# Keys made ahead of the maximum, score rows read in place, and node sums moved behind the chunks, in a two-layer graph kernel

**Profile.** One profiled execution on the slowest core, in us unless ns is written; L12 is line 12 of the kernel. 1 busy time (PEld: TensorE's weight loads), 2 busy tenths in 40 slices (PEclk: granted clock), 3 DMA queues, 4 the chain that ended last, 5 costly groups with the idle time before them and its releaser, 6 DMA issues.

```text
span 395.8 us, 8586 instructions
## 1 busy us (share of the span) xinstructions
PE 382.2 (97%) x3334; PEld 303.9 (77%) x3334; DVE 226.0 (57%) x731; ACT 205.7 (52%) x445; POOL 74.9 (19%) x141
## 2 busy tenths in 40 slices
PE   3899999999999999999999999999999999999996
PEld 2798888988988988988988988987544554554596
DVE  5767889897777777777777777775210310110112
ACT  4779998677668667668667668652110000000000
POOL 4953100038051060021131130020242000000000
PEclk9999999999999999999999999999999999999999
DMA  7999999003999969502859855000099992000000
GB/s 239 99 109 106 107 108 108 9 3 104 124 107 107 107 66 107 50 1 27 79 56 77 80 54 53 0 1 0 3 103 107 125 125 46 27 19 10 27 28 28
DMA packets 15127, 27.05 MB, mean 68 GB/s; under 512 B 1920, under 2 KB 2816, under 8 KB 14976
## 3 DMA queue, kind: packets, MB, share of 16 engines
q0 software_dynamic: 11792, 22.30, 55.4%
q1 hardware_dynamic: 3024, 4.39, 3.2%
q10 hardware_dynamic: 288, 0.07, 0.1%
HBM read 87.56 MB, written 2.11 MB: 227 GB/s over the span
## 4 chain that ended last, share of the span: by engine, by line
PE 86%; ACT 9%; POOL 2%; DVE 1%; DMA 1%; issue 0%; SPq 0%
PE aux L956 28%; PE acc L872 25%; PE aux L875 19%; ACT XAB L416 5%; PE acc L880 4%; PE acc L878 3%; ACT key L381 3%; PE acc L939 2%; PE aux L913 2%; DMA x<-x_dram 1%; PE aux L788 1%; PE aux L907 1%; POOL rs L267 1%; ACT M L355 1%; POOL M L272 1%; PE aux L818 1%
## 5 line engine op out<-in xcount | busy, mean ns | idle before, releaser
L872 PE MATMUL acc<-XAB,pos 128*128 128x258 f16 x1008 | 225.1, 273 | 1.4 <-DVE neg L608 1.4
L875 PE MATMUL aux<-XAB,neg 128*128 128x258 f16 x672 | 151.0, 272 | 0.0
L381 ACT ACTIVATE key<-s_now,bsj 128x512 fp8e4<-128x512 f32 x192 | 123.6, 710 | 31.5 <-DVE neg L608 30.2
L872 PEld LDWEIGHTS acc<-XAB,pos 128*128 128x128 fp8e4 x1008 | 98.3, 98 | 11.5 <-DVE neg L608 2.1
L956 PE MATMUL aux<-M,h 128*128 128x512 fp8e4 x384 | 84.2, 379 | 0.0
L880 PE MATMUL acc<-XAB,neg 128*128 128x129 f16 x336 | 74.9, 223 | 0.0
L878 PE MATMUL acc<-XAB,neg 128*128 128x129 f16 x336 | 73.7, 219 | 0.0
L875 PEld LDWEIGHTS aux<-XAB,neg 128*128 128x128 fp8e4 x672 | 65.4, 97 | 8.0
L956 PEld LDWEIGHTS aux<-M,h 128*128 128x128 f16 x384 | 37.5, 98 | 43.5
L601 DVE TENSOR_TENSOR pos<-M,key 128x512 uint32<-128x512 uint32 x64 | 44.2, 691 | 43.9 <-PE acc L880 29.0
L769 DVE TENSOR_TENSOR tt<-acc,b 128x128 f32<-128x128 f32 x32 | 7.2, 284 | 90.6 <-PE acc L939 90.6
(11 more groups left out here) (105 smaller groups left out, 311.8 us busy)
## 6 DMA issues: line engine op xcount, KB each, us to landing
M<-adj_dram POOLq DMA_DIRECT2D x64, 256.0 KB, 11.1
XAB<-adj_dram POOLq DMA_DIRECT2D x16, 256.0 KB, 19.7
x<-x_dram SPq DMA_DIRECT2D x8, 256.0 KB, 4.7
out_dram<-x SPq DMA_DIRECT2D x7, 256.0 KB, 2.0
s_row<-s_dram POOLq DMA_DIRECT2D x1, 1280.0 KB, 7.0
out_dram<-x SPq DMA_DIRECT2D x1, 128.0 KB, 1.8
out_dram<-x SPq DMA_DIRECT2D x2, 64.0 KB, 1.5
w<-w_dram ACTq DMA_DIRECT2D x1, 64.0 KB, 4.1
```

The lines of the kernel that those rows point to most:

```text
L381: last = a(key[:, o + k * IG:o + (k + 1) * IG].bitcast(F8), s_now[:, :], ACT.Relu, bias=bsj[:, j:j + 1], scale=BIG, saturate=False)
L872: mm(acc[b][:, 0:2 * W], dp, XA[:, j, :, :].rearrange("p k w -> p (k w)"), start=first, stop=end, skip_group_check=True)
L875: last = mm(aux[b][:, 0:2 * W], dn, XB[:, j, :, :].rearrange("p k w -> p (k w)"), start=first, stop=end, skip_group_check=True)
```

**Old kernel.**

| | before |
|---|---|
| median of 3 runs | 397.81 us |
| the profiled execution's own time | 397.56 us |
| its span in the trace | 395.8 us |
| PE busy | 382.2 us (97%) |
| DVE busy | 226.0 us (57%) |
| ACT busy | 205.7 us (52%) |
| POOL busy | 74.9 us (19%) |
| PE's share of the chain that ended last | 86% |
| ACT's share of it | 9% |
| granted TensorE clock, mean | 1.0 of full speed |

**Computes.**

```python
# x: (4096, 128) f32; adj: (4096, 4096) int32, 1 with probability 0.0039
def attention(x, adj, W, a):
    h = x @ W.T
    s_i, s_j = h @ a[:128], h @ a[128:]
    e = leaky_relu(s_i[:, None] + s_j[None, :], negative_slope=0.2)
    att = softmax(where(adj > 0, e, -9e15), axis=1)
    return att @ h

def layer1(adj, x, W, b):
    return relu((adj * adj) @ x @ W + b)

h = maximum(layernorm(x), 0)
x = x + attention(h, adj, W0, a)
h = maximum(layernorm(x), 0)
x = x + layer1(adj, h, W1, b1)
```

**Modification.** ScalarE's keys read `s_row` instead of a copy of the group's row in `s_now`, which is gone. All three keys of chunk 0 and two of the three of chunk 1 are made before ScalarE waits for the maximum; for this `bsj` and `nsj` of the first eight node tiles are made early (`sj_early`), from scores that are taken group by group out of PSUM. On GpSimd the deviations of the first two quarters stand ahead of the first load of the adjacency matrix, and most loads stand behind all the deviations. TensorE sums 2 node tiles before the maximum is spread, 8 before row 1, and 3 behind each of chunks 1 to 6 and 4 behind chunk 7. VectorE copies their sum within group 1 instead of ahead of it.

```diff
--- before.py
+++ after.py
@@ -68,7 +68,7 @@
 HB = NJ // XH
 NT = 3
 KACT = 3
-SUMS = (8, 16, 24)
+SUMS = (2, 10, 13, 16, 19, 22, 25, 28, 32)
 LATE = (NJ - NT * NB) // 4
 PAIRED = NB - 1
 BIG = 2.0 ** 90
@@ -108,7 +108,6 @@
         pos = sb("pos", [P, 2 * CH], U8)
         neg = sb("neg", [P, 2 * CH], U8)
         s_row = sb("s_row", [P, N], F32)
-        s_now = sb("s_now", [P, IG], F32)
         XAB = sb("XAB", [P, 2 * NJ * 2 * W], F16)
         XA = XAB[:, 0:NJ * 2 * W].rearrange("p (j k w) -> p j k w", k=2, w=W)
         XB = XAB[:, NJ * 2 * W:].rearrange("p (j k w) -> p j k w", k=2, w=W)
@@ -201,8 +200,8 @@
 
         e_steps, e_made = sems("e_steps e_made")
 
-        row_now, act_keys, keys_made, pos_made, neg_made = sems(
-            "row_now act_keys keys_made pos_made neg_made")
+        cols_read, sj_early, act_keys, keys_made, pos_made, neg_made = sems(
+            "cols_read sj_early act_keys keys_made pos_made neg_made")
 
         block_summed, u_high, v_high, u_low, u_made, u_joined = sems(
             "block_summed u_high v_high u_low u_made u_joined")
@@ -306,11 +305,15 @@
                 e_step(p.tensor_scalar(d, d, 1.0, 0.0, ALU.mult, ALU.min))
 
             early = NT * NB
-            for q in range(XQ):
-                x_deviations(q)
-                load_adj(0, (2 * q, 2 * q + 1))
+            x_deviations(0)
+            x_deviations(1)
+            load_adj(0, (0,))
+            x_deviations(2)
+            load_adj(0, (1,))
+            x_deviations(3)
             pool.wait_ge(x_devs, XQ)
             p.tensor_scalar(rsc[:, :], rs[:, :], SC, 0.0, ALU.mult, ALU.add).then_inc(rsc_made, 1)
+            load_adj(0, range(2, NCH))
             pool.wait_ge(less_max, 1)
             pool.wait_ge(si_made, 2)
             e_args(0, early)
@@ -364,23 +367,16 @@
                     act.wait_ge(si_turned, 1)
                     a(s_turned[0:NB, :], aux[0][0:NB, 0:P], ACT.Copy).then_inc(s_turned_made, 1)
 
-            def row_for_keys(g):
-                act.wait_ge(act_keys, g * NCH)
-                a(s_now[:, :], s_row[:, ds(g * IG, IG)], ACT.Copy).then_inc(row_now, 1)
-
-            def keys_free(g, c, t):
-                if c == 0:
-                    act.wait_ge(row_now, g + 1)
-                if not (isinstance(t, int) and t < 2):
+            def keys(g, c, first=0, end=KACT):
+                t, o = g * NCH + c, (c % 2) * CH
+                if t >= 2:
                     act.wait_ge(neg_made, t - 1)
-
-            def keys(c, n=KACT):
-                o = (c % 2) * CH
-                for k in range(n):
+                for k in range(first, end):
                     j = c * CJ + k
-                    last = a(key[:, o + k * IG:o + (k + 1) * IG].bitcast(F8), s_now[:, :], ACT.Relu,
-                             bias=bsj[:, j:j + 1], scale=BIG, saturate=False)
-                last.then_inc(act_keys, 1)
+                    last = a(key[:, o + k * IG:o + (k + 1) * IG].bitcast(F8), s_row[:, g * IG:(g + 1) * IG],
+                             ACT.Relu, bias=bsj[:, j:j + 1], scale=BIG, saturate=False)
+                if end == KACT:
+                    last.then_inc(act_keys, 1)
 
             def high_part(g, b):
                 act.wait_ge(block_summed, g * (NCH * NB) + ((NCH - 1) * NB + b + 1))
@@ -419,10 +415,10 @@
 
             act.wait_ge(row_summed, 1)
             a(s_row[:, 0:IG], aux[0][:, :], ACT.Copy).then_inc(row_made, 1)
-            a(s_now[:, :], aux[0][:, :], ACT.Copy).then_inc(row_now, 1)
-            act.wait_ge(sj_made, 2)
-            keys_free(0, 0, 0)
-            keys(0)
+            act.wait_ge(row_made, 1)
+            act.wait_ge(sj_early, 2)
+            keys(0, 0)
+            keys(0, 1, end=2)
             act.wait_ge(less_max, 1)
             a(Fs[:, 0:NJ], et[:, 0:NJ], ACT.Exp).then_inc(f_made, 1)
             a(Fs[:, NJ:], et[:, 0:NJ], ACT.Exp, scale=0.2).then_inc(f_made, 1)
@@ -434,11 +430,14 @@
             act.wait_ge(si_turned, 2)
             a(s_turned[:, :], aux[0][0:early, 0:P], ACT.Copy).then_inc(s_turned_made, 1)
             high_of_f(1)
+            keys(0, 1, first=2)
             for c in range(NCH - 1):
                 high_of_f(2 * c + 2)
                 high_of_f(2 * c + 3)
-                keys_free(0, c + 1, c + 1)
-                keys(c + 1)
+                if c:
+                    if c == 1:
+                        act.wait_ge(sj_made, 2)
+                    keys(0, c + 1)
                 if c < NT - 1:
                     act.wait_ge(row_summed, c + 2)
                     a(s_row[:, (c + 1) * IG:(c + 2) * IG], aux[1 - c][:, :], ACT.Copy).then_inc(row_made, 1)
@@ -446,19 +445,13 @@
             made_e(0, early)
             act.wait_ge(e_made, 1)
 
-            def next_group(g):
-                row_for_keys(g)
-                keys_free(g, 0, g * NCH)
-                keys(0)
-
             def group(g):
-                keys_free(g, 1, g * NCH + 1)
-                keys(1)
+                keys(g, 0)
+                keys(g, 1)
                 for b in range(NB):
                     high_part(g - 1, b)
                 for c in range(2, NCH):
-                    keys_free(g, c, g * NCH + c)
-                    keys(c)
+                    keys(g, c)
                     if c == 4:
                         turned(g - 1)
                     if c == 6:
@@ -471,7 +464,6 @@
                     made_e(early, NJ)
                     act.wait_ge(e_made, 2)
                     act.wait_ge(row_here, 16)
-                next_group(g)
                 group(g)
             for b in range(NB):
                 high_part(NG - 1, b)
@@ -532,6 +524,13 @@
             cols = aux[1][:, 0:2 * NT * NB].rearrange("p (j k) -> p j k", k=2)
             sj = s_cols[:, NJ:2 * NJ]
             early = NT * NB
+            s_cols2 = s_cols[:, :].rearrange("p (k j) -> p j k", k=2)
+
+            def scores_of(g):
+                r = slice(g * NB, (g + 1) * NB)
+                return dv.tensor_tensor(s_cols2[:, r, :], cols[:, r, :],
+                                        rs[:, r].unsqueeze(2).to_broadcast([P, NB, 2]), ALU.mult)
+
             statistics(0)
 
             dve.wait_ge(a_here, 16)
@@ -542,15 +541,20 @@
             turned_x(1)
             dve.wait_ge(cols_summed, 1)
             dve.wait_ge(x_devs, 1)
-            dv.tensor_tensor(s_cols[:, 0:NB], cols[:, 0:NB, 0], rs[:, 0:NB], ALU.mult).then_inc(si_made, 1)
+            scores_of(0).then_inc(si_made, 1)
             statistics(3)
             turned_x(2)
+            dve.wait_ge(cols_summed, 2)
+            scores_of(1).then_inc(cols_read, 1)
+            dve.wait_ge(cols_read, 1)
+            dv.tensor_scalar(bsj[:, 0:2 * NB], sj[:, 0:2 * NB], BIG, None, ALU.mult).then_inc(sj_early, 1)
+            dv.tensor_scalar(nsj[:, 0:2 * NB], sj[:, 0:2 * NB], -1.0, None, ALU.mult).then_inc(sj_early, 1)
             dve.wait_ge(wa_made, 1)
             for g in range(NT, NG):
                 scores(g)
             dve.wait_ge(cols_summed, NT)
             dve.wait_ge(x_devs, XQ)
-            step(dv.tensor_tensor(sj[:, 0:early], cols[:, :, 1], rs[:, 0:early], ALU.mult))
+            scores_of(2).then_inc(si_made, 1)
             dve.wait_ge(scores_made, NG - NT)
             step(dv.tensor_tensor(sj[:, early:], sj_raw[:, early:], rs[:, early:], ALU.mult))
             settle()
@@ -558,9 +562,8 @@
             step(dv.reduce_max(smx[:, :], sj, AX_X))
             settle()
             dv.tensor_scalar(tt[:, 0:P], ident[:, :], smx[:, 0:1], None, ALU.mult).then_inc(smax_made, 1)
-            dv.tensor_scalar(bsj[:, :], sj, BIG, None, ALU.mult).then_inc(sj_made, 1)
-            dv.tensor_scalar(nsj[:, :], sj, -1.0, None, ALU.mult).then_inc(sj_made, 1)
-            dv.tensor_tensor(s_cols[:, NB:early], cols[:, NB:, 0], rs[:, NB:early], ALU.mult).then_inc(si_made, 1)
+            dv.tensor_scalar(bsj[:, 2 * NB:], sj[:, 2 * NB:], BIG, None, ALU.mult).then_inc(sj_made, 1)
+            dv.tensor_scalar(nsj[:, 2 * NB:], sj[:, 2 * NB:], -1.0, None, ALU.mult).then_inc(sj_made, 1)
 
             def keys(g, c, t, n=KACT, end=CJ):
                 o = (c % 2) * CH
@@ -678,7 +681,7 @@
                 last.then_inc(h2_made, 1)
 
             dve.wait_ge(row_made, 1)
-            dve.wait_ge(sj_made, 2)
+            dve.wait_ge(sj_early, 2)
             keys(0, 0, 0)
             dve.wait_ge(smax_spread, 1)
             step(dv.reduce_max(S[:, :], aux[2][:, 0:P], AX_X))
@@ -707,9 +710,6 @@
             dve.wait_ge(row_made, NT)
             keys(1, 0, NCH)
 
-            dve.wait_ge(lone_summed, 1)
-            dv.tensor_copy(lone[:, 0:F], aux[3][:, 0:F]).then_inc(lone_made, 1)
-
             def group(g, late=False):
                 t = g * NCH
                 paired = not (isinstance(g, int) and g == 1)
@@ -719,6 +719,10 @@
                 gather(g - 1, [1], paired)
                 gather(g - 1, [2, 3], paired)
                 split(g, 1, t + 1, late)
+                if not paired:
```

(12 more changed lines are left out.)

**Outcome.** Run time went down by 0.54%.

The changed kernel takes 395.05 us (median of 8 runs, 394.67 to 396.92), the kernel before 397.70 us (median of 8, 397.14 to 398.11). The ratio is 0.9946 (95% interval 0.9933 to 0.9960). The runs of the changed kernel fall into two clusters, five at 394.67 to 395.22 us and three at 396.42 to 396.92 us; the profiled execution (396.51 us, span 394.6 us) is of the upper one, so it shows 1.05 us of gain against 397.56 us where the medians show 2.65 us.

What follows compares the result with a forecast made beforehand. A start-up chain to about 61 us, then TensorE, was taken as the bound. Gains of 3.6 and 1.9 us ahead of the first chunk, partly given back in TensorE-bound chunks, left 2.8 us: 395.0 us, range 393.7 to 396.6 us.

Steps and rivals of the forecast that it cites:

- the exponentials: ScalarE, after the maximum: start near 21.3 instead of 24.97 us, 3.6 us earlier, as the maximum no longer waits behind eight node sums.
- only the end of group 0 matters: TensorE, busy without notable gaps from about 61 us: only a shift of when it finishes group 0 changes the time.
- ScalarE's last pass over x: Start-up, waiting for GpSimd: with deviations issued before adjacency loads, it begins about 2 us earlier, near 15.1 us.
- The first chunk: TensorE, group 0: moves from 30.16 to about 24.7 us; chunk 1 follows 4.85 us later plus some 0.4 us waiting, 29.9 us.
- The seven chunks with 22 node sums: TensorE becomes group 0's bound: chunks 25.5 us, sums 6.4 us; group 0 ends near 61.8 instead of 64.6 us.
- The gain of 1.9 us from sums no longer standing ahead of the first chunk: TensorE, between row 1 and the first chunk: eight node sums removed from there, making the first chunk another 1.9 us earlier.
- The way to a slower time: Maximum stays late: TensorE starts about 28.3 us, group 0 ends near 65 us, 398.2 us; chances: within 0.2% 0.04, slower 0.03.
- the later copies: Copies into s_now that fall away later: on an engine that isn't the bound, so they give nothing.

**Why the forecast was right in its sum and wrong in where it came from.**

The changed kernel takes 395.05 us against 397.70 us. The main cause of the gain lies on ScalarE and GpSimd, ahead of and in group 0: with all node sums where they had been, and the rest of the change kept, the kernel took 394.66 us. What is left of the change so carries the whole gain, and the moved node sums brought nothing. Two of its parts were put back one at a time. Putting two loads of the adjacency matrix back behind each quarter of x alone gave 396.41 us, 1.36 us slower: GpSimd then issues loads while ScalarE waits for its next bias, and the exponentials begin at 23.25 instead of 21.75 us. Putting ScalarE's keys of chunk 1 back behind the maximum alone gave 396.38 us, 1.33 us slower. The two add up to 2.69 us, and the whole gain is 2.65 us. That they add is argued and not shown, since no run has both put back. The sizes are rough as well, because the changed kernel's median comes from two clusters of runs, 394.67 to 395.22 us and 396.42 to 396.92 us: by the means the gain is 2.11 us (397.63 to 395.52 us) and the two parts cost 0.89 and 0.88 us.

Point by point:

- That only the end of group 0 matters was right. From the first paired matmul of group 1 to the end, eight profiles show 332.81 to 332.95 us.
- ScalarE's last pass over x was forecast near 15.1 us and began at 14.95 us; the exponentials were forecast at 21.3 us and began at 21.75 us, against 24.97 us before.
- The first chunk was forecast at 24.7 us and chunk 1 at 29.9 us. This step failed. In the profiled run they began at 26.68 and 32.84 us, because TensorE was at half speed: the sixteen matmuls of the node sums behind the maximum took 3.62 us (2.29 us before), row 1 2.07 us (1.15), the first part of the first chunk 3.26 us (1.95). The forecast took all durations from the stretch at full speed and moved them to an earlier time, at which the engine was not there yet. With eleven otherwise useless matmuls at the start the sums still took 3.62 us, but the row and the first chunk took 1.18 and 1.96 us, chunk 1 began at 30.00 us, and the kernel took 394.17 us.
- The seven chunks with 22 node sums were forecast at 31.9 us and took 30.8 us (32.84 to 63.62 us). The matmuls were right (3.62 us a chunk against 3.64 us); the sums were put at 6.4 us and took 5.3 us (six times 0.72 us and 0.95 us), since the 0.66 us for two tiles that they were sized by held the drain of the last one.
- The gain of 1.9 us from sums no longer standing ahead of the first chunk is in the sum, and the runs don't bear it out. Those sums have to be made in group 0 anyway; placed late, they make TensorE the bound at 4.35 us a chunk, while without them the chunks follow every 4.17 to 4.18 us. Leaving the 22 late sums out gave only 1.85 us, since ScalarE and VectorE are close behind.
- The way to a slower time, a maximum that comes late, was priced at 398.2 us. With eight instead of two tiles ahead of the maximum and the rest left late, the kernel took 398.17 us, but by another mechanism than named: the exponentials were only 1.7 us later (23.47 us) and a further loss came from the clock.

The total was met, 395.0 forecast against 395.05 us, because errors cancelled: by the 332.9 us from the begin of group 1 to the end, the median stands for a group 1 that begins near 62.2 us, where 61.8 us was forecast. The chunk starts that were missed by up to 2.9 us were partly paid by the sums, 1.1 us, and partly, as it seems, by runs in which the clock rose earlier: a run of the same instructions up to chunk 1 reached it at 30.85 us instead of 32.84 us. The forecast named neither, so that it met the total to 0.05 us is luck.

That this is the clock is shown where the profile records it. With the matmuls added at the start, the granted clock was 0.50 (1.2 GHz) from 15 to 20 us, and the node sums, at 20.5 to 24.1 us and still beside 0.50, took the same 3.62 us as in the changed kernel. In the changed kernel's own rows the granted clock reads 1.00 throughout, even where matmuls take nearly twice their time; there durations are the better witness. The Trainium skill, "TensorE: Matmul & The Clock Gate", section "What's actually happening", states that the engine's default is the slow level and that activity releases it. By that rule, the traces agree in direction: the slow stretch stands at the start, with the added matmuls the first four matmuls behind them took 0.82 instead of 1.22 us, and TensorE fell back after a stretch in which it was busy for 2.68 of 5 us. But the release can come late: in the changed kernel TensorE was busy for 9.55 us from 10 to 20 us, and its matmuls still ran at half speed up to about 29 us. The same page, section "Seeing it yourself", warns that the recorded clock events are not to be trusted alone, and the 1.00 beside 3.62 us agrees.

With eight tiles ahead of the maximum and two behind it, most runs took about 1.5 us more than the profiled one, and the granted clocks of its runs give a reason: three runs at 396.81 to 396.93 us have a mean granted clock of 0.996, seven at 397.68 to 398.70 us one of 0.991, which is an estimated 3.2 and 7.1 us at half speed. The other two, 397.94 and 398.02 us at 1.000, are not explained by it.

What stays open: what of the half-speed loss falls on each run of the changed kernel, as only one execution of each kernel was profiled and the clock's record shows nothing there; why the release came as late as 29 us in it; and what the keys of chunk 0 made early and the dropped copy of the row are worth, which no run put back alone. The forecast put the later copies at nothing, and that was not tested.

**What to carry to other kernels.**

When work is moved to an earlier time on TensorE, price it at the speed that the engine has at that time: compare the duration of one form of matmul along the trace before using it. Freeing an engine ahead of a critical step can open a gap behind it; with six node tiles moved from behind the maximum to ahead of it, TensorE idled for 1.80 us and the kernel took 3.1 us more. With eight tiles put behind the maximum all the same, it cost nothing, though that kernel also had 14 fewer tiles behind its chunks, so the gap alone was not isolated. When a change has several parts, put back one at a time: here two parts cost about 1.3 us each when put back, and moving the node sums, forecast at 1.9 us ahead of the first chunk, brought none. Where a kernel's runs fall into clusters, compare more than the median, and look at the mean granted clock of every run before explaining it from the one that was profiled.

**What the runs showed of the hardware.**

- The granted clock in the records read 1.00 in stretches in which matmuls ran at about half speed, in traces without an earlier recorded fall. Sixteen 128x128 f32 matmuls took 3.62 us there and 2.29 us at full speed; 3.62 us also stood beside a recorded 0.50. In the changed kernel this lasted to about 29 us, with TensorE busy for 9.55 us from 10 to 20 us.
- TensorE fell back from full to half speed in the middle of dense work: behind an idle gap of 1.80 us, at 23.9 to 25.7 us, the clock read 1.00 up to 27 us and 0.50 from 28 to 31 us.
- One and the same stream of instructions reached chunk 1 at 30.85 us in one run and at 32.84 us in another, and the changed kernel's eight runs lie in two clusters, 394.67 to 395.22 us and 396.42 to 396.92 us.
- With eleven matmuls more at the start the mean granted clock was 0.978 to 0.987 in all six runs, against 0.999 or 1.000 in all eight without them: the clock rose early and fell again in every one. In one run of five of the kernel with the node sums back, with nothing added, it did the same.
